# Two cross-attention layers on eight cores: VectorE's chained small operations as items of their own in the program's order

## What was changed

The second operation of several chains of VectorE gets a letter of its own: the aggregation (`2`) and the variance (`3`) of the statistics, and the low parts of the second layer's normalized input (`4`) and of its queries (`5`). VectorE forms minus the mean beside the variance, and GpSimd's `root` multiplies by it in place of a product and a change of sign. `PROLOGUE` and `PATTERN` are written anew: `PROLOGUE` has two more warming matmuls (`z`) and takes in a sum of absolute weights (`A`) from the steps, and one move of keys (`G`) and one load (`I`) have gone from it into the steps. The diff shows six of the sixteen lines of `PATTERN`.

```diff
-PROLOGUE = "WVCWflyseflClttttesusttttsutttutttttPTfyumMfttttuGtIIE"
+PROLOGUE = "WVCWlfyzzlsCefltetttssuttutttstItutttttPTfyumtttMfttEAu"
 PATTERN = (
-    "buaGtt abtt utba btttutAattp PpAAbtaAtpptT tabqgm Mbatt btBppptaq",
-    "abttp tcbHta takbL aBtpkb btttPaTppkttH bampk aMtbtpIt ab",
-    "tBUptbta LtpUbta tpabttkhckk ktbtPJapt bTta pdtbMaitppm bat tpabK",
...
-    "tadb btptact pbatMtt tbPaEpip ibtappT tbatoo SmbtapRp btta",
-    "baL NtRbtttapp bttatStc ba ppbtPTappN tbMttampx xaXbp tabttqq",
-    "Lbap bYtpttaZcttwpp ba ttatbtpt PTabwtJt bapmwMitK abtp ttpwtba",
...
+    "tIbtuaGt baGt utatb bttptauttp APpAbtatAptT btaqgm bat bBtMtpptaq",
+    "abHttpcp ab tatkbtt Latb kbttPaTkppBHtmt btapp aMbtkBt aIb",
+    "tpptUbta tLpUbta tpbattkhckk ktbtPaJpt tab pbdTtiatppm tba tapMbK",
...
+    "aLtb tbpatct pbtEaMtt tbPia pipbatpT pttbaoo mSRb2ap aLtb3tttp",
+    "abt NttRba btttapSMp23ct ba ppbtPTappN ttbtamXp xx4abp abttqqt",
+    "abp bY5tpZtatcLtwppt ba tttabtpt PabwTtMtJ bapmwKit bta pttwwpbat",
...
              "d": [("divide", u, c) for u, c in CHUNKS],
              "A": [("sum_abs", n, m) for n, m in enumerate((K, V, Q, O))],
              "S": [("stats", n) for n in range(4)],
+             "2": [("gathered", n) for n in range(4)],
+             "3": [("variance", n) for n in range(4)],
+             "4": [("low_x1", half) for half in range(2)],
+             "5": [("low_q1", half) for half in range(2)],
              "R": [("root", n) for n in range(4)],
              "N": [("standard", n) for n in range(4)],
              "X": [("split_x1", half) for half in range(2)],
...
         nm_parts = sb("nm_parts", [P, 2, QB, LANES, 2, 2], F32R)
         stats = sb("stats", [P, QB, 6])
         mv = sb("mv", [P, QB, 2])
+        rstd = sb("rstd", [P, QB])
         var = sb("var", [P, QB])
-        rstd = sb("rstd", [P, QB])
+        minus_mean = sb("minus_mean", [P, QB])
+        mhalf = sb("mhalf", [P, QB])
         shift = sb("shift", [P, QB])
-        mhalf = sb("mhalf", [P, QB])
         absum = sb("absum", [P, 4])
         gam = sb("gam", [P, 4])
         thr = sb("thr", [P, 2, 4])
...
         res_ready = sem("res_ready")
         y_ready = sem("y_ready")
         stat_link = sem("stat_link")
+        root_link = sem("root_link")
         var_ready = sem("var_ready")
-        root_link = sem("root_link")
+        mean_ready = sem("mean_ready")
         rstd_ready = sem("rstd_ready")
         norm_link = sem("norm_link")
         y0_ready = sem("y0_ready")
...
         def last_piece(item):
             return item in FULL_COUNT and PART_COUNT[part_of(item)] == FULL_COUNT[item]
 
-        def split_full(eng, ops, item):
+        def split_low(eng, ops, item):
 
             hi, lo = part_src(item)
-            n = PART_NUMBER[item]
+            eng.wait_ge(part_high, PART_NUMBER[item] + 1)
+            ops.tensor_tensor(lo, full_of(item), hi.bitcast(F32), ALU.subtract).then_inc(part_low, 1)
+
+        def split_full(eng, ops, item, later=False):
+
+            hi = part_src(item)[0]
             eng.wait_ge(part_full, PART_COUNT[item])
 
             if item[0] == "k" and item[1] == 1:
...
                 for c in range(NC):
                     wait_q_stacked(eng, item[1] - 1, c)
             ops.tensor_copy(hi, full_of(item)).then_inc(part_high, 1)
-            eng.wait_ge(part_high, n + 1)
-            ops.tensor_tensor(lo, full_of(item), hi.bitcast(F32), ALU.subtract).then_inc(part_low, 1)
+            if not later:
+                split_low(eng, ops, item)
 
         def placed_rows(eng, placed, u, c):
 
...
                 dve.wait_ge(*((y_ready, QB * (n // 2 + 1)) if n % 2 == 0 else (y0_ready, n // 2 + 1)))
                 for qb in range(QB):
                     nc.vector.bn_stats(stats[:, qb, :], src[:, qb, :]).then_inc(stat_link, 1)
+
+            def gather_stats(n):
+
                 dve.wait_ge(stat_link, n * 2 * QB + QB)
                 for qb in range(QB):
                     nc.vector.bn_aggr(mv[:, qb, :], stats[:, qb, :]).then_inc(stat_link, 1)
+
+            def variance(n):
+
                 dve.wait_ge(stat_link, n * 2 * QB + 2 * QB)
                 nc.vector.tensor_scalar(var[:], mv[:, :, 1], LN_EPS, None, ALU.add).then_inc(var_ready, 1)
+                nc.vector.tensor_scalar(minus_mean[:], mv[:, :, 0], -1.0, None, ALU.mult).then_inc(mean_ready, 1)
 
             def join_max(G, stage):
 
...
                 dve.wait_ge(x1_full, NC * (half + 1))
                 x1_hi = x_hl[:, 0, :, 0:HQ]
                 nc.vector.tensor_copy(x1_hi, x1_t[:]).then_inc(x1_high, 1)
+
+            def low_x1(half):
+
                 dve.wait_ge(x1_high, half + 1)
-                nc.vector.tensor_tensor(x_hl[:, 1, :, 0:HQ], x1_t[:], x1_hi.bitcast(F32), ALU.subtract
+                nc.vector.tensor_tensor(x_hl[:, 1, :, 0:HQ], x1_t[:], x_hl[:, 0, :, 0:HQ].bitcast(F32), ALU.subtract
                                         ).then_inc(x1_low, 1)
 
             nc.vector.memset(ones[:], 1.0).then_inc(ones_set, 1)
...
                     elif item[0] == "split_x1":
                         split_x1(item[1])
                     elif item[0] == "split_q1":
-                        split_full(dve, nc.vector, ("q1", 2 + item[1]))
+                        split_full(dve, nc.vector, ("q1", 2 + item[1]), True)
+                    elif item[0] == "low_q1":
+                        split_low(dve, nc.vector, ("q1", 2 + item[1]))
+                    elif item[0] == "low_x1":
+                        low_x1(item[1])
+                    elif item[0] == "gathered":
+                        gather_stats(item[1])
+                    elif item[0] == "variance":
+                        variance(item[1])
             divide_last()
             for item in PLAN[STEPS]:
                 if item[0] in VECTOR_KINDS and item[0] != "dens":
...
                 nc.gpsimd.tensor_tensor(r, src, bo[:, l:l + 1, :].to_broadcast([P, QB, D]), ALU.add
                                         ).then_inc(res_ready, 1)
 
+            def root(n):
+
+                pool.wait_ge(var_ready, n + 1)
+                nc.gpsimd.tensor_tensor(rstd[:], var[:], mhalf[:], ALU.pow).then_inc(root_link, 1)
+                pool.wait_ge(root_link, n + 1)
+                pool.wait_ge(mean_ready, n + 1)
+                nc.gpsimd.tensor_tensor(shift[:], minus_mean[:], rstd[:], ALU.mult).then_inc(rstd_ready, 1)
+
             def divide(u, c):
                 rows = placed_rows(pool, attn_placed, u, c)
                 for qb in range(QB):
...
                     qs = slice(P * qb, P * qb + P)
                     nc.gpsimd.tensor_tensor(attn[rows, c, qs], attn[rows, c, qs], dens[rows, c, qs], ALU.mult
                                             ).then_inc(attn_ready, 1)
-
-            def root(n):
-                pool.wait_ge(var_ready, n + 1)
-                nc.gpsimd.tensor_tensor(rstd[:], var[:], mhalf[:], ALU.pow).then_inc(root_link, 1)
-
-                pool.wait_ge(root_link, 2 * n + 1)
-                nc.gpsimd.tensor_tensor(shift[:], mv[:, :, 0], rstd[:], ALU.mult).then_inc(root_link, 1)
-                pool.wait_ge(root_link, 2 * n + 2)
-                nc.gpsimd.tensor_scalar(shift[:], shift[:], -1.0, None, ALU.mult).then_inc(rstd_ready, 1)
 
             nc.gpsimd.memset(mhalf[:], -0.5)
             nc.gpsimd.memset(spread_flat.bitcast(F32), 0.0).then_inc(spread_zeroed, 1)
```

More of the change, by code:

```diff
@@ L60 @@
 TAIL_VALUES = 2
-PROLOGUE = "WVCWflyseflClttttesusttttsutttutttttPTfyumMfttttuGtIIE"
+PROLOGUE = "WVCWlfyzzlsCefltetttssuttutttstItutttttPTfyumtttMfttEAu"
 PATTERN = (
-    "buaGtt abtt utba btttutAattp PpAAbtaAtpptT tabqgm Mbatt btBppptaq",
-    "abttp tcbHta takbL aBtpkb btttPaTppkttH bampk aMtbtpIt ab",
-    "tBUptbta LtpUbta tpabttkhckk ktbtPJapt bTta pdtbMaitppm bat tpabK",
-    "tBtpttabp bttUapct attbp taUtbpD PbTLtaDp bttam pabMtLt bttappt",
-    "tadb btptact pbatMtt tbPaEpip ibtappT tbatoo SmbtapRp btta",
-    "baL NtRbtttapp bttatStc ba ppbtPTappN tbMttampx xaXbp tabttqq",
-    "Lbap bYtpttaZcttwpp ba ttatbtpt PTabwtJt bapmwMitK abtp ttpwtba",
[L72 to L80, removed]
+    "tIbtuaGt baGt utatb bttptauttp APpAbtatAptT btaqgm bat bBtMtpptaq",
+    "abHttpcp ab tatkbtt Latb kbttPaTkppBHtmt btapp aMbtkBt aIb",
+    "tpptUbta tLpUbta tpbattkhckk ktbtPaJpt tab pbdTtiatppm tba tapMbK",
+    "tBtpttabp bttUapct aDttbp tatbp PbTtap bttaDm padMLbttUt btappt",
+    "aLtb tbpatct pbtEaMtt tbPia pipbatpT pttbaoo mSRb2ap aLtb3tttp",
+    "abt NttRba btttapSMp23ct ba ppbtPTappN ttbtamXp xx4abp abttqqt",
+    "abp bY5tpZtatcLtwppt ba tttabtpt PabwTtMtJ bapmwKit bta pttwwpbat",
+    "dtwbtatp btattcp abttwwt abttp PtbTatpLt batpmt bpa tbtMatpp",
+    "attbp attbLptc abt bttatPi Mbpat ppdatTbiot abmp ttaoS23tbpp",
+    "baN attpbt attpbc ttS23atRb tPappbtTLtN bZapptpx XxabtM4Rm btptatLqq",
+    "Yhbap5 btttac pab btttpa tpiMJPTpbatt bpmta tbattp tbtap",
+    "btatpD Kbtadtp cbat tpbtatDp tbPtTapt batpm battpL aMbtt",
```

(4 more changed lines are left out.)

## What the kernel has to compute

```python
def layer0(query, key_value):
    Q, K, V = (rows @ W.T + b for rows, W, b in ...)          # 16 heads of 16
    attn = softmax(Q @ K.T / sqrt(16))
    x = (attn @ V) @ W_o.T + b_o + query
    mu, var = mean(x), mean(square(x - mu))
    return (x - mu) / sqrt(var + 1e-5) * ln_gamma + ln_beta

def layer1(x, context):
    def bit_quant(W):
        gamma = mean(abs(W))
        return clip(round(W / (gamma + 1e-5)), -1, 1) * gamma
    xn = layer_norm(x)                                         # with its own gamma and beta
    q = xn @ bit_quant(Wq).T + bq
    k, v = (context @ bit_quant(W).T + b for W, b in ...)
    out = softmax(q @ k.T * 16 ** -0.5) @ v
    return x + out @ bit_quant(Wo).T + bo
```

## The kernel as it stood

| | before |
|---|---|
| time, median of 3 runs | 260.0 us (258.14 to 261.36) |
| profiled execution, its own time | 259.51 us |
| its span, slowest core (core 6) | 258.0 us |
| spans of the 8 cores | 252.7 to 258.0 us |
| granted TensorE clock, core 6 / core 3 | 0.977 / 0.995 of full |
| TensorE busy | 238.4 us (92%) |
| VectorE busy | 196.1 us (76%) |
| ScalarE busy | 179.4 us (70%) |
| GpSimd busy | 89.0 us (35%) |
| row maxima on VectorE | 256 of 683 ns, 160.5 us |

### One profiled run, no edit

The page is one execution under the profiler, slowest core; times in us unless marked ns, Lnnn a source line. Parts: engine busy times, 40 slices in busy tenths (PEclk is TensorE's granted clock), DMA queues, the critical chain, the costliest instruction groups (busy, mean ns, idle before and its releaser), DMA issues.

```text
span 258.0 us, 7531 instructions; the slowest of 8 cores (252.7 to 258.0 us)
## 1 busy us (share of the span) xinstructions
PE 238.4 (92%) x2118; PEld 145.8 (57%) x2118; DVE 196.1 (76%) x372; ACT 179.4 (70%) x363; POOL 89.0 (35%) x103
## 2 busy tenths in 40 slices
PE   7989998999899979998999999988999999999983
PEld 7846666665564536654556565565465455655531
DVE  5448669868869978987788999797899899892004
ACT  2344258897686856779697877679778788688850
POOL 1299399498850782350301001151213001000110
PEclk9999799999999997999999999999999999999996
DMA  5718219403744910000221000000311001101101
GB/s 125 253 33 209 77 66 220 151 24 93 226 107 74 207 44 20 4 12 4 75 67 23 25 4 20 4 12 8 108 34 31 5 15 23 54 3 24 27 10 41
DMA packets 11658, 16.51 MB, mean 64 GB/s; under 512 B 3124, under 2 KB 8564, under 8 KB 11620
## 3 DMA queue, kind: packets, MB, share of 16 engines
q1 hardware_dynamic: 10648, 14.44, 22.0%
q0 software_dynamic: 528, 1.25, 1.6%
q10 hardware_dynamic: 444, 0.34, 0.6%
HBM read 4.79 MB, written 0.52 MB: 21 GB/s over the span
## 4 chain that ended last, share of the span: by engine, by line
PE 63%; SPq 7%; DMA 7%; POOL 7%; issue 6%; DVE 6%; ACT 2%; ACTq 0%; DVEq 0%; POOLq 0%
PE po L801 20%; PE ps L778 15%; PE ring L673 14%; PE ring L639 4%; DMA cols<-col_consts 4%; PE ring L649 3%; PE ps L631 3%; DVE negmax L1031 3%; DMA q_stack<-strip 3%; SPq L520 3%; POOL w_hl L1243 1%; SPq L474 1%; SPq L472 1%; PE ring L681 1%; POOL y L1291 1%
## 5 line engine op out<-in xcount | busy, mean ns | idle before, releaser
L1031 DVE TENSOR_REDUCE negmax<-ring 128x1 f32<-128x512 f32 x256 | 160.5, 683 | 22.8 <-PE ring L673 21.5
L963 ACT ACTIVATE probs<-ps 128x512 f32<-128x512 f32 x256 | 137.4, 599 | 32.4 <-PE ps L778 29.7
L778 PE MATMUL ps<-q_stack,k_stack 64*128 64x256 f32 x512 | 89.0, 310 | 4.9 <-DMA q_stack<-strip 2.9
L673 PE MATMUL ring<-k_stack,q_stack 64*128 64x512 f32 x256 | 84.1, 452 | 0.8 <-DVE negmax L1031 0.3
L778 PEld LDWEIGHTS ps<-q_stack,k_stack 64*128 64x128 f32 x512 | 62.7, 187 | 31.7 <-issue 29.1
L801 PE MATMUL po<-probs,vx 128*32 128x256 f32 x768 | 57.2, 391 | 0.6 <-ACT o_raw L935 0.4
L673 PEld LDWEIGHTS ring<-k_stack,q_stack 64*128 64x128 f32 x256 | 40.1, 186 | 24.2 <-issue 22.1
L1214 POOL TENSOR_TENSOR attn<-attn,dens 128x128 f32<-128x128 f32 (+1 forms) x16 | 7.0, 455 | 100.2 <-DMA dens<-strip 78.6
L801 PEld LDWEIGHTS po<-probs,vx 128*32 128x32 f32 x768 | 17.6, 108 | 18.1 <-issue 9.7
L801 PE MATMUL po<-probs,k_split 128*32 128x256 f32 x256 | 19.4, 389 | 0.3 <-ACT o_raw L935 0.2
L649 PE MATMUL ring<-wo,attn 128*128 128x256 f32 x32 | 9.5, 428 | 1.9 <-DVE attn L1072 1.5
(11 more groups left out here) (128 smaller groups left out, 222.2 us busy)
## 6 DMA issues: line engine op xcount, KB each, us to landing
k_stack<-k_split SPq DMA_DIRECT2D x12, 256.0 KB, 4.7
k_stack<-k_split_next SPq DMA_DIRECT2D x9, 256.0 KB, 4.5
q_stack<-q_split SPq DMA_DIRECT2D x9, 128.0 KB, 2.1
probs<-ctxT SPq DMA_DIRECT2D x2, 512.0 KB, 7.6
attn<-o_raw SPq DMA_DIRECT2D x15, 64.0 KB, 2.0
q_stack<-q_split POOLq DMA_DIRECT2D x6, 128.0 KB, 2.0
dens<-strip SPq DMA_DIRECT2D x5, 128.0 KB
y<-w_rest SPq DMA_DIRECT2D x2, 256.0 KB, 6.6
```

Of the source, the lines that this page charges most:

```text
L673: mm = nc.tensor.matmul(dst, q_stack[lane, 2 * g + j, at:at + P], k_stack[l][lane, 2 * g + j, BANK * kh:BANK * kh + BANK], start=True, sto ...
L778: mm = nc.tensor.matmul(ps[:, n % SCORE_BANKS, HQ * j:HQ * j + HQ], k_stack[l][lane, 2 * g + j, P * kb:P * kb + P], q_stack[lane, 2 * g + ...
L963: nc.scalar.activation(probs[:, s % PROBS, BANK * i:BANK * i + BANK], ps[:, n % SCORE_BANKS, :], ACT.Exp, scale=SCALE).then_inc(probs_read ...
L1031: nc.vector.tensor_reduce(negmax[:, G % 2, qb, i, j, kh:kh + 1], src, AX.X, ALU.max, negate=True).then_inc(vector_emptied, 1)
```

## Measured

Run time went down by 1.4%.

| | before | after |
|---|---|---|
| time, median | 259.91 us (6 runs) | 255.63 us (6 runs, 254.78 to 257.66) |
| ratio | | 0.9858, 95% interval 0.9817 to 0.9899 |
| span of the profiled execution, slowest core | 258.0 us | 253.2 us |
| spans of the 8 cores | 252.7 to 258.0 us | 249.4 to 253.2 us |
| mean of the 8 spans, over all compared runs | 255.2 us | 251.7 us |

The kernel is 4.3 us faster; 1.5 us had been forecast. The measured time lies at the lower edge of the stated range (255.3 to 261.8 us).

What follows compares the result with a forecast made beforehand. The prediction took TensorE and VectorE, both close to full in the middle, as the bound. It summed 260.0 - 0.9 (net VectorE gain) - 0.6 (entered for the new order) = 258.5 us, between 255.3 and 261.8.

Steps and rivals of the forecast that it cites:

- Two engines are nearly full in the middle: From 140 to 160 us TensorE is busy 19.78 us and VectorE 18.56, so little can be won there.
- Filling VectorE's gaps: Gaps in four statistics chains (0.84 us) and waits of low parts of q1 and x1: 1.6 us of VectorE come free.
- the product with minus one: On VectorE beside the variance, four times about 0.17 us, so 0.7 us go back and about 0.9 us net remain.
- some tenths: GpSimd has one small operation less in each root, bringing normalization forward by some tenths where the order must use it.
- The new order: Reductions, projections and moves change places; the head and the stretch from 60 to 140 us may give about 1 us.
- The way to the other side: Moved items put new waits into both full engines: 0.93 us more in each of four stretches, about 263.7 us; slower 0.06.

## Afterwards

### Why the prediction had the direction right and a third of the size

The main cause of the outcome is one that the forecast did not name: the order within SyncE's queue. An interval is here the time between the ends of two successive groups, as the median of the eight cores. Ahead of the fourth of the sixteen groups SyncE's queue issued six transfers of the next layer's keys in 7.35 us and two placements of a finished group's result, and only then the placement of the row maxima that TensorE needed; TensorE stood still for 1.34 us. The new order puts three of the six transfers and the two placements behind the maxima. With nothing but the items of this queue moved (one item that moves keys by three transfers, and two items that place a result by two transfers each), the kernel before went from 258.77 to 256.89 us (ratio 0.9889, 0.9827 to 0.9952), and the group's interval from 12.65 to 11.16 us. With only these three items put back in the changed kernel, the interval was 12.64 us again and the time 256.15 us in place of 255.63.

The steps of the forecast, one by one:

- **Two engines are nearly full in the middle, so there is little to win there.** That held. From 140 to 160 us TensorE's busy time rose by 0.17 us only. Most of the gain came before 95 us. Another 0.9 us came around steps 71 to 89 of the 128, in the ninth to twelfth group, where the new order takes work out of an interval that VectorE and TensorE had both nearly filled (12.25 and 12.16 of 12.47 us busy). With these steps in the old order three intervals were 0.9 us longer together and the time was 256.0 us, which by itself is not clear of the changed kernel's.
- **Filling VectorE's gaps gives 1.6 us, the product with minus one takes 0.7, so 0.9 us are left.** This step failed in its mechanism. The cut chains are hardly cut: on VectorE only three small places have another operation between the parts, and where a reduction stands between aggregation and variance it waited 0.18 us for its own tile. With these places joined again the kernel took 254.57 us, no more than the changed kernel's 255.63. The 0.7 us that the code alone does give in the old order (two intervals shorter by 0.34 and 0.33 us; time ratio 0.9981, 0.9937 to 1.0025, so not clear of noise by itself) come from GpSimd: its inverse square root of the variance has one operation less behind it, 1.10 in place of 1.43 us, and ScalarE, which waits for it, starts the normalization 0.3 us sooner. The forecast called this "some tenths" and left it out of its sum. That the total comes near (0.9 and 0.7) is chance.
- **The new order gives "about 1 us", entered in the sum as 0.6.** This is the mis-sized term, and the text and the sum did not even agree. Its pieces, measured as the mean span of all cores, are 1.1 to 2.1 us for the three queue items, 0.6 for steps 71 to 89 and 0.9 for prologue and steps 0 to 23, together 2.6 to 3.6 us; each is known to some tenths only. The forecast looked at TensorE's busy share alone. The kernel's page named "DMA q_stack<-strip" as releaser of 2.9 us of TensorE's idle time, the largest entry, and SyncE's timeline would have shown what stood ahead of it; the change moves just those letters, in a line of `PATTERN` that the diff above leaves out.
- **The clock was left out of the sum.** In the kernel before, five of eight cores had one or two stretches at 1.2 GHz and spans of 255.5 to 258.0 us; the three cores without had 252.7 to 253.3 us. The time is that of the slowest core. The changed kernel had two such stretches on two cores. With the old start in the new order six cores had one again. With the three queue items alone the mean clock went from 0.989 to 0.994, yet seven of the eight stretches of the kernel before stood ahead of the place where these items were moved. Two of its drops, at 66.97 and 96.01 us, followed waits of TensorE of 1.2 and 1.4 us; one at 27.74 us followed 6 us in which TensorE idled for 0.32 us. So the higher clock is part of the gain, and what brought it stays open apart from the start.
- **The way to the other side, new waits in both full engines, did not come.** The fifth group's interval is 1.1 us longer and the sixth's 1.1 us shorter, which is work moved between them; the fifteenth's is 0.3 us longer, and that is the only loss above 0.1 us that no neighbour takes back.

### What to carry to other kernels

When an order of work is rewritten, first ask what each wait of the bound engine waits for and then read the issuing queue ahead of that transfer: a small urgent transfer behind a row of large ones waits for their issue, and here moving three entries was worth more than any other piece of the rewrite that was tried. On eight cores the slowest one sets the time, so read the granted clock of every core before a difference of 1 or 2 us is put down to the order. Cutting a chain gave nothing here; whether other ready work really stands between the parts is read from the order and not from the presence of new items.

### What the runs showed that was not expected

- An issue on SyncE's queue is not one price. Behind a row of key transfers the placements of a result took 1.19 and 1.34 us; in the kernel after, behind one small transfer, 0.51 and 0.57 us. The six key transfers took 7.35 us together; in the kernel after three took 3.99 us in the old place and the other three 1.93 us in the new one.
- Waits of TensorE as short as 1.2 and 1.4 us stood ahead of drops to half the clock, on some cores and not on others of the same execution that had the same kind of wait: core 0 of the kernel before waited 1.34 us at 89.4 us and kept its full clock.
- The clock also fell where TensorE had hardly waited: at 104.78 us on core 7 of the kernel after, it had idled for 0.26 us in the 6 us ahead, and with the three queue items put back in the changed kernel four cores show such a drop between 106 and 109 us.
